# The first unit's x and Wk packed in three parts on two queues, and GpSimd's first low halves in another order

**Profile.** One profiled execution on the slowest core, in us unless ns is written; L12 is line 12 of the kernel. 1 busy time (PEld: TensorE's weight loads), 2 busy tenths in 40 slices (PEclk: granted clock), 3 DMA queues, 4 the chain that ended last, 5 costly groups with the idle time before them and its releaser, 6 DMA issues.

```text
span 264.6 us, 5237 instructions
## 1 busy us (share of the span) xinstructions
PE 257.3 (97%) x1996; PEld 243.4 (92%) x1996; DVE 210.7 (80%) x391; ACT 146.6 (55%) x216; POOL 131.1 (50%) x88
## 2 busy tenths in 40 slices
PE   8999999989999999999999999999999999999992
PEld 7877988879999999999999999999999999999990
DVE  2976879998865979978949699899978859558664
ACT  4795776546554846392834455737274464532761
POOL 0995776605583164448525355184754325312551
PEclk9999999999999999999999999999999999999996
DMA  7944000403900010000000000000000000100102
GB/s 261 411 146 155 0 2 13 149 1 126 316 12 2 0 42 1 2 0 0 2 0 2 1 0 2 5 0 0 2 0 2 0 0 2 41 2 0 43 0 79
DMA packets 5796, 12.10 MB, mean 46 GB/s; under 512 B 546, under 2 KB 2572, under 8 KB 5772
## 3 DMA queue, kind: packets, MB, share of 16 engines
q1 hardware_dynamic: 5340, 11.12, 11.9%
q10 hardware_dynamic: 432, 0.66, 0.7%
HBM read 10.73 MB, written 1.05 MB: 45 GB/s over the span
## 4 chain that ended last, share of the span: by engine, by line
PE 95%; DVE 2%; issue 1%; ACT 1%; POOLq 0%; POOL 0%
PE ps L451 19%; PE ps L599 16%; PE ps L551 10%; PE ps L553 9%; PE ps L641 7%; PE ps L532 6%; PE ps L572 5%; PE ps L667 3%; PE ps L427 3%; PE ps L481 3%; PE ps L557 2%; PE ps L515 2%; PE ps L463 2%; PE ps L502 1%; PE ps L581 1%; PE ps L763 1%
## 5 line engine op out<-in xcount | busy, mean ns | idle before, releaser
L1561 POOL TENSOR_TENSOR by_sin<-by_sin,cos_sin 128x1024 f32<-128x1024 f32 x18 | 43.9, 2440 | 48.9 <-ACT by_sin L803 48.9
L803 ACT ACTIVATE by_sin<-ps 64x1024 f32<-64x1024 f32 (+1 forms) x40 | 39.1, 978 | 30.5 <-PE ps L451 29.6
L1566 POOL TENSOR_TENSOR q_lo<-qf,q_hi 128x512 fp32r<-128x512 f32 x24 | 36.2, 1510 | 30.1 <-ACT q_hi L803 30.0
L553 PE MATMUL ps<-state,qf 128*128 128x129 f32 x224 | 43.3, 275 | 0.0
L451 PE MATMUL ps<-xc_lo,w_hi 128*128 128x256 f32 x144 | 42.9, 298 | 0.0
L451 PE MATMUL ps<-xc_hi,w_lo 128*128 128x256 f32 x144 | 40.7, 282 | 0.0
L451 PE MATMUL ps<-xc_hi,w_hi 128*128 128x256 f32 x144 | 40.6, 282 | 0.0
L1082 DVE TENSOR_TENSOR by_cos<-ps,cos_sin 128x1024 f32<-128x1024 f32 x18 | 22.0, 1223 | 17.9 <-ACT by_sin L803 17.7
L553 PEld LDWEIGHTS ps<-state,qf 128*128 128x128 f32 x224 | 34.0, 192 | 0.0
L599 PE MATMUL ps<-wo_hi,at_lo 128*128 128x256 f32 x116 | 32.9, 284 | 1.0 <-DVE at_lo L1175 1.0
L599 PE MATMUL ps<-wo_lo,at_hi 128*128 128x256 f32 x116 | 32.7, 282 | 0.0
(11 more groups left out here) (162 smaller groups left out, 667.3 us busy)
## 6 DMA issues: line engine op xcount, KB each, us to landing
raw_ffn<-wo_t SPq DMA_DIRECT2D x4, 512.0 KB, 4.1
raw_ffn<-w_t SPq DMA_DIRECT2D x3, 640.0 KB, 4.6
raw_ffn<-w_in SPq DMA_DIRECT2D x3, 512.0 KB, 7.8
xt<-x_t SPq DMA_DIRECT2D x4, 256.0 KB, 6.4
raw<-w_in SPq DMA_DIRECT2D x2, 512.0 KB, 6.2
x_all<-x_seq SPq DMA_DIRECT2D x2, 512.0 KB, 6.4
out<-x_all SPq DMA_DIRECT2D x7, 128.0 KB, 1.7
cos_sin<-tables SPq DMA_DIRECT2D x3, 256.0 KB, 4.6
```

The lines of the kernel that those rows point to most:

```text
L553: last = nc.tensor.matmul(o, qf[(GROUPS * pair + g) % 2][:, h, c * P:(c + 1) * P], state[:, g, 0:VW], start=False, stop=True)
L803: return nc.scalar.activation(out_ap, in_ap, ACT.Copy)
L1561: nc.gpsimd.tensor_tensor(by_sin[u % 2][:, :, :], by_sin[u % 2][:, :, :], sin, ALU.mult).then_inc(g_sin, 1)
L1566: nc.gpsimd.tensor_tensor(q_lo[n % 2][:, :, :], qf[(GROUPS * pair + g) % 2][:, :, c * P:(c + 1) * P], q_hi[n % 2][:, :, :].bitcast(F32), A ...
```

**Timings so far.**

| | before |
|---|---|
| time, median of 3 runs | 266.64 us (266.60 to 267.19) |
| the profiled execution: its time, its span | 266.35 us, 264.6 us |
| TensorE matmul busy | 257.3 us (97% of the span) |
| VectorE, ScalarE, GpSimd busy | 210.7, 146.6, 131.1 us |
| share of TensorE in the chain that ended last | 95% |
| the first 30 us of that chain | TensorE from 1.05 us on, without another engine |
| granted TensorE clock, 0 to 200 us | 1.00 |
| data moved by DMA in the first 30 us | 6.44 MB, mean 215 GB/s |

**Computes.**

```python
q = (x @ Wq.T).reshape(...)            # 16 heads
k = (x @ Wk.T).reshape(...)            # 4 heads
v = (x @ Wv.T).reshape(...)
q = q * cos + _rotate_half(q) * sin
k = k * cos + _rotate_half(k) * sin
qf = elu(q) + 1.0
kf = elu(k) + 1.0
# causal linear attention: state += k v^T, z += k; out = (q . state) / (q . z + eps)
x = _layernorm(x + attention(x) @ Wo.T)
x = _layernorm(x + (silu(x @ w1q.T) * (x @ w3q.T)) @ w2q.T)
```

**Change tried.** Three arrays in memory are laid out anew. `first_t` has three blocks of 128 partitions by 512 columns: x of chunk 0 with the first half of Wk's rows 0 to 127; the second half of those rows with x of chunk 1; and Wk's rows 128 to 255. The first block is loaded in two halves of 64 partitions, one on each queue, the second block on the SyncE queue, the third on the ScalarE queue. The first two land in the buffers `probs` and `attn`, which are free at the time. TensorE's first unit waits for the parts that each matmul reads instead of for the whole x. ScalarE and VectorE split x by chunks, and ScalarE and GpSimd split K in three instructions instead of one. GpSimd's order becomes low K, low Q1, both halves of Q0's sine product, low Q0, low Q2, sine product of unit 2, and, after unit 2 has been rotated, low Q3. The raw x of later pairs is loaded as before, from an array without the first pair.

```diff
...
@@ -111,6 +111,13 @@
         scale = sb("scale", [P, 12])
 
 
+
+
+        first_parts = [probs, attn]
+        first_x = [first_parts[0][:, 0:DM], first_parts[1][:, GW - DM:GW]]
+        first_x = [a.rearrange("p (k t) -> p k t", k=KT) for a in first_x]
+        first_k = [first_parts[0][:, DM:GW], first_parts[1][:, 0:GW - DM]]
+
         kft_first = x_all[:, CHUNKS // 2:, :]
 
         PLAIN_OUT = 2
...
@@ -288,7 +295,7 @@
         K, Q0, Q1, Q2, V, Q3 = range(6)
         SLOT = {K: 0, Q0: 1, V: 2, Q1: 3, Q2: 4, Q3: 5, 6: 6, 7: 3, 8: 4, 9: 5}
         HIGH = [K, Q0, Q1, Q2, Q3, 7, 8, V, 9, 6]
-        BY_POOL = [K, Q0, Q1, Q2, Q3, 7, 8, 9]
+        BY_POOL = [K, Q1, Q0, Q2, Q3, 7, 8, 9]
         BY_DVE = [V, 6]
         PIECE_OF_UNIT = [K, Q0, Q1, Q2, Q3]
 
@@ -305,8 +312,8 @@
 
         def loaded(eng, i):
             if i == K:
-                for k in range(KT):
-                    eng.wait_ge(s_k[k], 16)
+                for part in range(4):
+                    eng.wait_ge(s_first[part], 16)
                 return
             eng.wait_ge(s_w[SLOT[i]], 32 if i in (7, 8, 9) else 16)
 
@@ -342,8 +349,19 @@
         def rows(of, i):
             return of[i * P:(i + 1) * P, :]
 
-        def load_first_k(eng, k):
-            eng.dma_start(raw_piece(K)[:, k, :], rows(wk_t, k)).then_inc(s_k[k], 16)
+
+        def load_first(eng, part):
+            if part < 2:
+                at = slice(part * HALF, (part + 1) * HALF)
+                eng.dma_start(probs[at, :], first_t[at, :]).then_inc(s_first[part], 16)
+            elif part == 2:
+                eng.dma_start(attn[:, :], rows(first_t, 1)).then_inc(s_first[part], 16)
+            else:
+                eng.dma_start(raw_piece(K)[:, 1, :], rows(first_t, 2)).then_inc(s_first[part], 16)
+
+        def first_x_loaded(eng, c):
+            for part in [(0, 1), (2,)][c]:
+                eng.wait_ge(s_first[part], 16)
 
         def load_tables(eng, pair):
             eng.dma_start(cs[pair % 2][:, :, :], rows(tables, pair).rearrange("p (a t) -> p a t", a=2)
@@ -357,14 +375,14 @@
                 sp.dma_start(raw_piece(i), src).then_inc(s_w[SLOT[i]], 16)
 
             def load_xt(pair):
-                sp.dma_start(xt[pair % 2][:, :, :], rows(x_t, pair).rearrange("p (k t) -> p k t", k=KT)
+                sp.dma_start(xt[pair % 2][:, :, :], rows(x_t, pair - 1).rearrange("p (k t) -> p k t", k=KT)
                              ).then_inc(s_xt[pair % 2], 16)
 
             def load_cs(pair):
                 load_tables(sp, pair)
 
-            load_xt(0)
-            load_first_k(sp, 1)
+            load_first(sp, 0)
+            load_first(sp, 2)
             for i in (Q0, Q1, V, Q2):
                 load_piece(i)
             sp.dma_start(const[:, :], masks[:, :]).then_inc(s_const, 16)
@@ -415,26 +433,32 @@
         @block.tensor
         def _(pe):
             def project_raw(u):
-                pe.wait_ge(s_xt[0], 16)
                 if u:
                     loaded(pe, Q0)
                 for c in range(2):
+                    if u == 0:
+                        first_x_loaded(pe, c)
                     for k in range(KT):
-                        if u == 0 and c == 0:
-                            pe.wait_ge(s_k[k], 16)
                         for h in range(REP):
-
-                            last = nc.tensor.matmul(chunk_ps(u, c)[:, h, :],
-                                                    raw_piece(PIECE_OF_UNIT[u])[:, k, h * P:(h + 1) * P],
-                                                    xt[0][:, k, chunk_of(c)], start=(k == 0 and h == 0),
+                            if u == 0 and c == 0 and k == 0 and h == 2:
+                                pe.wait_ge(s_first[2], 16)
+                            if u == 0 and c == 0 and k and h == 0:
+                                pe.wait_ge(s_first[3], 16)
+                            if u == 0 and k == 0:
+                                w = first_k[h // 2][:, h % 2 * P:(h % 2 + 1) * P]
+                            else:
+                                w = raw_piece(PIECE_OF_UNIT[u])[:, k, h * P:(h + 1) * P]
+
+                            last = nc.tensor.matmul(chunk_ps(u, c)[:, h, :], w,
+                                                    first_x[c][:, k, :], start=(k == 0 and h == 0),
                                                     stop=k == KT - 1, skip_group_check=True)
                     last.then_inc(p_u if c else p_u0[u], 1)
 
             def project(u, a):
                 pair, r = divmod(u, UNITS)
                 if a == 0:
-                    pe.wait_ge(a_x, pair + 1)
-                    pe.wait_ge(v_x, pair + 1)
+                    pe.wait_ge(a_x, pair + 2)
+                    pe.wait_ge(v_x, pair + 2)
                     if u == 3:
                         pe.wait_ge(v_qf, 1)
                     elif u > 3:
@@ -460,7 +484,8 @@
                     pe.wait_ge(a_v, 1)
                     pe.wait_ge(s_xt[1], 16)
                 for k in range(KT):
-                    last = nc.tensor.matmul(v_ps(chunk), xt[pair][:, k, c * P:(c + 1) * P], raw_piece(V)[:, k, :],
+                    x = xt[pair][:, k, chunk_of(c)] if pair else first_x[c][:, k, :]
+                    last = nc.tensor.matmul(v_ps(chunk), x, raw_piece(V)[:, k, :],
                                             start=(k == 0), stop=(k == KT - 1))
                 last.then_inc(p_v, 1)
 
...
@@ -802,8 +827,20 @@
             def copy(out_ap, in_ap):
                 return nc.scalar.activation(out_ap, in_ap, ACT.Copy)
 
+            def split_first_x(c):
+                first_x_loaded(act, c)
+                copy(xc_hi[0][:, :, chunk_of(c)], first_x[c]).then_inc(a_x, 1)
+
+            def split_first_k():
+                loaded(act, K)
+                hi, _ = split_piece(K)
+                for i in range(2):
+                    copy(hi[:, 0, i * DM:(i + 1) * DM], first_k[i])
+                copy(hi[:, 1, :], raw_piece(K)[:, 1, :]).then_inc(a_w, 1)
+
             def split_x(pair):
-                act.wait_ge(s_xt[pair % 2], 16 * (pair // 2 + 1))
+
+                act.wait_ge(s_xt[pair % 2], 16 * ((pair + 1) // 2))
                 if pair >= 2:
                     act.wait_ge(p_u, unit(pair - 2, 4) + 1)
                     act.wait_ge(p_v, 2 * pair - 2)
@@ -1006,10 +1043,12 @@
                     normalise(0, 1)
 
 
-            load_first_k(act, 0)
+            load_first(act, 1)
+            load_first(act, 3)
             load_tables(act, 0)
-            split_x(0)
-            split_weight(K)
+            split_first_x(0)
+            split_first_x(1)
+            split_first_k()
             split_weight(Q0)
             split_weight(Q1)
             first_exps(0, 0)
@@ -1061,8 +1100,13 @@
 
         @block.vector
         def _(dve):
+            def split_first_x(c):
+                dve.wait_ge(a_x, c + 1)
+                nc.vector.tensor_tensor(xc_lo[0][:, :, chunk_of(c)], first_x[c],
+                                        xc_hi[0][:, :, chunk_of(c)].bitcast(F32), ALU.subtract).then_inc(v_x, 1)
+
             def split_x(pair):
-                dve.wait_ge(a_x, pair + 1)
+                dve.wait_ge(a_x, pair + 2)
                 nc.vector.tensor_tensor(xc_lo[pair % 2][:, :, :], xt[pair % 2][:, :, :],
                                         xc_hi[pair % 2][:, :, :].bitcast(F32), ALU.subtract).then_inc(v_x, 1)
 
@@ -1542,6 +1587,15 @@
                 pool.wait_ge(a_w, HIGH.index(i) + 1)
                 nc.gpsimd.tensor_tensor(lo, raw_piece(i), hi.bitcast(F32), ALU.subtract).then_inc(g_w, 1)
 
+            def split_first_k():
+                hi, lo = split_piece(K)
+                pool.wait_ge(a_w, 1)
+                for i in range(2):
+                    at = slice(i * DM, (i + 1) * DM)
+                    nc.gpsimd.tensor_tensor(lo[:, 0, at], first_k[i], hi[:, 0, at].bitcast(F32), ALU.subtract)
+                nc.gpsimd.tensor_tensor(lo[:, 1, :], raw_piece(K)[:, 1, :], hi[:, 1, :].bitcast(F32),
+                                        ALU.subtract).then_inc(g_w, 1)
+
             def first_q_times_sin(c):
                 if c:
                     pool.wait_ge(a_sh, 1)
@@ -1631,14 +1685,16 @@
                 if n == 29:
                     power2(0)
 
-            split_weight(K)
+            split_first_k()
+            split_weight(Q1)
+            first_q_times_sin(0)
+            first_q_times_sin(1)
             split_weight(Q0)
-            first_q_times_sin(0)
-            split_weight(Q1)
-            first_q_times_sin(1)
             split_weight(Q2)
+            times_sin(2)
+
+            pool.wait_ge(v_ro, 3)
             split_weight(Q3)
-            times_sin(2)
             for n in range(SLOTS):
                 slot(n)
             gate_low(12)
@@ -1679,8 +1735,10 @@
     q = [wq[:, g * GW:(g + 1) * GW] for g in range(GROUPS)]
     arrays = {
         "x_seq": lay(side(x)),
```

(10 more changed lines are left out.)

**Forecast.** TensorE was taken to bound the kernel, with 95% of the chain of waits. Three gaps before 20 us gave 0.87 us, cut to 0.63 us by unit 3's wait: 266.64 - 0.63 = 266.0 us, range 265.3 to 266.8 us.

**After the run.** The edit cost 0.92% of the run time.

The changed kernel takes 269.38 us (median of 6 runs, 268.29 to 270.05) beside 266.91 us for the kernel before (6 runs, 266.46 to 267.56). The ratio is 1.0092, with a 95% interval of 1.0074 to 1.0110: slower by 2.5 us, where 266.0 us was forecast. The profiled execution took 269.76 us with a span of 268.0 us; that of before 266.35 us with 264.6 us. The two differ by 3.4 us, a little more than the medians do.

The account below looks back on a forecast made before the run.

Parts of the forecast that it names:

- three gaps of TensorE: TensorE's idle or slow stretches before 20 us: first weight load, loads of the first two units, unit 2; together 0.87 us gained.
- a wait given back: At unit 3, which needs low Q2, ending at 19.08 us: start near 19.12 instead of 18.88 us, leaving 0.63 us gained.
- The first weight load waits 0.26 us for x after the warm-up: TensorE's start: this 0.26 us wait goes, with half as many bytes ahead of the load.
- I count 0.2 us: First two units' 64 weight loads (7.33 us): up to 0.4 us may be waiting for Wk's second half; 0.2 us counted gained.
- this 0.41 us: Unit 2's first weight load, due at 14.74 us, came at 15.15 us behind low Q1; Q1 ahead of Q0 removes the delay.
- The way to slower that was named: Late half-partition loads or split x and K: TensorE waits some 0.9 us for Q0's feature map before first slots, 267.5 us.
- the 0.10 that it got: Whole kernel: the chance given to its becoming slower by over 0.3%.

**Why the prediction was wrong.**

The forecast was 266.0 us with a range of 265.3 to 266.8 us: 0.63 us faster, from three gaps of TensorE less a wait given back. The kernel became 2.5 us slower.

**The main cause.** Wk's second half (rows 128 to 255) landed too late, and TensorE waited for it. In the changed kernel it landed at 7.19 us, where TensorE began to wait for it at 6.06 us; in the kernel before it had landed at 5.4 us with no wait. Two parts of the change each make loads at this place late, and the runs do not say which is the larger.

The first is that the block with the first x goes as two loads of 64 partitions, one on each queue. With Wk's second half back on the SyncE queue and these half loads kept, the kernel took 267.72 us, 1.0050 times the kernel before. Splitting nothing but the first x into two such loads, both on the SyncE queue, in the kernel before, made it 1.0092 times as long. That this is the ratio of the whole change doesn't make it the same loss: in its one trace TensorE waited for x itself, until 5.82 us, and not for Wk. The bytes moved from 2 to 6 us go the same way: 287 to 302 GB/s in the profiles of the four kernels with such half loads, 337 to 366 GB/s in the four without. In the changed kernel the halves themselves were not late (both had landed by about 4.2 us, the next part of x and Wk at 4.7 us); Wk's second half, behind one of them on the ScalarE queue, was. The Trainium skill, "DMA: Bandwidth & Descriptors", section "Rules for kernel authors", says of two transfers to disjoint halves of the partitions that they share the same engines and advises one transfer of 128. The runs agree with the advice: the halves of x alone cost 2.4 us.

The second is that Wk's second half moved to the ScalarE queue, behind another load. Put there behind Wk's first half, with no half loads, the kernel before took 268.66 us (1.0077). In its trace the wait for Wk made 1.3 us and the tables, pushed one place back, another 1.0 us; from 4 to 6.5 us ScalarE's queue moved 162 packets of mostly 2 KB and SyncE's 183 of mostly 4 KB. With the first block loaded whole on SyncE's queue, so that Wk's second half stood first on ScalarE's, the changed kernel came down to 267.17 us (1.0035): that mends both parts at once. Their shares of the 2.5 us can't be told apart or added up.

**What the wait turned into.** The two profiled executions differ by 3.4 us. The late load alone made 1.96 us of it: TensorE's ninth weight load, the first that needs Wk's second half, came at 7.23 us instead of 5.27 us. Another 1.56 us is half pace: the 16 loads behind it came every 0.21 us instead of 0.113 us, until 10.6 us. The 8 loads ahead of it came as slowly, so the full pace had not been reached when the wait began. The Trainium skill, "TensorE: Matmul & The Clock Gate", section "Part 1: The HAM clock gate", says that the slow clock is the default and that activity releases it. One trace shows a fall: in the kernel with Wk's second half moved to SyncE's queue, TensorE had been at full pace and was idle for 2.34 us, and the granted clock was 0.50 (1.2 GHz) from 8 to 11 us. Such a fall does not follow every wait: in the kernel with only Wk's second half moved, and in the one with only x in halves, TensorE was idle for 1.16 and 1.71 us in these first microseconds and then loaded every 0.113 us. With the wait of the changed kernel filled by four products on ones, the loads behind it had full pace in the one trace, but Wk's second half landed 1.4 us later still there, and the median was 268.95 us. And part of the half pace is chance: the kernel before with GpSimd's order alone lost 0.6 us to it in one profile with the loads as they were. How the 2.5 us of the medians divide between waiting and half pace stays open.

Step by step:

- *"The first weight load waits 0.26 us for x after the warm-up; with half as many bytes ahead of it this goes."* The load came at 4.28 instead of 4.37 us, 0.09 us earlier. The idle time was that of the weight loads; the chain of matmuls had gone from the warm-up to the first product at 4.41 us without a gap. The weight loads, said further up to show the gaps better, show here gaps that cost nothing.
- *"I count 0.2 us, because 768 KB must still land for the whole unit."* This is the gain that was counted for Wk's second half coming sooner, and it is the step that failed: instead of 0.2 us gained, its landing cost 1.96 us in the profiled execution, with 1.56 us of half pace behind it. It took bytes ahead as the measure of when a load lands, and counted a gain for a load that had landed in time for all but 0.1 us. How the bytes are cut (64 partitions) and where they stand in the queues moved the landing by 1.8 us the wrong way, from 5.4 to 7.19 us. TensorE needs that half after 8 weight loads in either kernel; there was no slack to lose.
- *"With Q1 ahead of Q0 this 0.41 us goes."* That is the gap ahead of unit 2, put down to its late low half. It was 0.09 us: with GpSimd's order alone unit 2 took 2.87 us instead of 2.96 us in the chain, and the kernel 266.88 us beside 266.82 us, which is no measurable gain. The first weight load of unit 2 was 0.41 us late, but the matmul ahead of it runs 0.43 us, so that the load had that long to come without being missed.
- *Low Q2 ends at 19.08 us and holds up unit 3, which gives back 0.24 us.* Not so in any run: with the order alone it ended at 19.88 us and TensorE went on to unit 3 at 20.51 us without a gap. Low Q2 was 0.80 us later than computed, as high Q1 had ended at 10.26 us instead of 9.43 us, and unit 3 was later still. Its first matmul had come only at 20.02 us in the kernel before too, against 19.75 us for its weight load.
- The way to slower that was named had the half loads landing late, but priced it at 0.9 us through Q0's feature map, 267.5 us. Loads that land late were the mechanism, but the one that counted was Wk's second half, behind the half load, on the nearest path: TensorE's own wait. The half pace was not in the sum at all. It should have been the first question, with more than the 0.10 that it got.

In the chain of the kernel before, TensorE has no gap ahead of 20 us, and only two stretches stand above the least that any of these traces shows: unit 2 (2.96 us against 2.87 us) and the products of the first two units (7.48 us against 7.38 us with x in halves). So the most that this change could have gained there was, by my estimate from these rows, 0.1 to 0.2 us, and it put the loads that TensorE could least wait for at risk.

**What to carry to other kernels.**

Load the first operands whole, over all 128 partitions, and put the load that is needed next in line on the same queue ahead of everything larger. Two half loads look like less to wait for; here they landed in time, and the load behind them landed 1.8 us later than before. Read gaps of TensorE from the chain of matmuls, not from the weight loads: here a weight load that came 0.41 us late behind a matmul of 0.43 us cost only 0.09 us. A new wait early in a kernel may also cost the pace behind it. Here the 16 loads behind the wait lost about 1.6 us, while two other kernels with a wait of 1.2 to 1.7 us lost none, so price it as the wait with a chance of about as much again.

**What the runs showed of the hardware that was not expected.**

- Behind a load of 64 partitions the next issue took 0.56 to 0.58 us on SyncE and 0.82 us on ScalarE, instead of 0.42 and 0.45 us; and from 3.5 to 4 us a queue with two loads outstanding moved 2 packets.
- With nothing changed ahead of it, TensorE's 64 weight loads of the first two units took 7.33 us in one execution and 8.13 us in another: the moment of the full pace moves from run to run. The records of the granted clock begin at that moment in both traces (4.4 and 6.1 us), and ahead of it the profile shows 1.00 though the loads come at half pace.
- The spread of the times is wider with the disturbed start: 266.2 to 267.6 us for the kernel before, 267.7 to 270.9 us with x in halves.
